# All sixteen row transposes of a unit ahead of its twelve hidden-state products

### What does this kernel compute?

```python
h = jnp.maximum(_layernorm(x), 0.0)                  # (6250, 128)
seq = h[dst].reshape(6250, 32, 128)
def step(carry, x_t):                                # 32 steps
    h, c = carry
    gates = x_t @ w_ih.T + h @ w_hh.T + b            # (n, 512)
    i, f, g, o = jnp.split(gates, 4, axis=-1)
    c = sigmoid(f) * c + sigmoid(i) * tanh(g)
    return (sigmoid(o) * tanh(c), c), None
out = x + h_last @ w_lin.T + b_lin
```

### What was edited?

In a unit after the first step, the transposes of the input and output rows, and the wait for the output bank that stands between them, move ahead of the hidden-state products of cand and forget. The increment of `rows_used` (or `tail_used`) moves with the last transpose. No instruction is added or removed.

```diff
                     rows_in(FORGET)
+                    rows_in(INPUT)
+                    output_bank_free(i, k)
+                    rows_in(OUTPUT).then_inc(tail_used if is_tail else rows_used, 1)
                     if k == sched.width and isinstance(i, int) and i == 0:
                         pe.wait_ge(w_split, 2)
 ...
                     hidden_in(CAND).then_inc(cand_summed, 1)
                     hidden_in(FORGET).then_inc(forget_summed, 1)
-                    rows_in(INPUT)
-                    output_bank_free(i, k)
-                    rows_in(OUTPUT).then_inc(tail_used if is_tail else rows_used, 1)
                     hidden_in(INPUT).then_inc(input_summed, 1)
                     hidden_in(OUTPUT).then_inc(output_summed, 1)
```

### Where does the old version spend its time?

One profiled execution on the slowest core, in us unless ns is written; L12 is line 12 of the kernel. 1 busy time (PEld: TensorE's weight loads), 2 busy tenths in 40 slices (PEclk: granted clock), 3 DMA queues, 4 the chain that ended last, 5 costly groups with the idle time before them and its releaser, 6 DMA issues.

```text
span 1983.6 us, 41254 instructions
## 1 busy us (share of the span) xinstructions
PE 1888.6 (95%) x11166; PEld 1539.5 (78%) x11166; DVE 1366.7 (69%) x2409; ACT 1419.6 (72%) x2549; POOL 1455.4 (73%) x1543
## 2 busy tenths in 40 slices
PE   5899999999999999999999999999999999999998
PEld 2358788888888888787777887777877778877787
DVE  5787667776676676666666666666666666666665
ACT  3686777777777777777777777777777777777775
POOL 6466777777777777777777777777777777777774
PEclk9999999999999999999999999999999999999999
DMA  7666677777767676677766777777777776776776
GB/s 225 211 196 195 211 216 214 214 214 214 214 215 214 215 213 215 214 213 215 215 213 215 214 215 214 214 215 213 216 213 215 214 214 213 214 214 214 215 224 178
DMA packets 152348, 422.09 MB, mean 213 GB/s; under 512 B 33646, under 2 KB 46370, under 8 KB 152228
## 3 DMA queue, kind: packets, MB, share of 16 engines
q0 software_dynamic: 120656, 393.58, 65.0%
q1 hardware_dynamic: 31422, 27.13, 4.4%
q10 hardware_dynamic: 150, 0.27, 0.1%
HBM read 404.84 MB, written 16.02 MB: 212 GB/s over the span
## 4 chain that ended last, share of the span: by engine, by line
POOL 45%; issue 21%; DVE 15%; ACT 9%; PE 8%; POOLq 1%; SPq 1%; DMA 0%; DVEq 0%; ACTq 0%
POOL rows L384 45%; DVE cell L862 4%; ACT cell L621 4%; DVE input_part L847 4%; DVE h_lo L881 4%; ACT ps L615 4%; PE ps L408 2%; PE ps L514 2%; PE ps L526 1%; PE ps L527 1%; PE ps L528 1%; ACT tanh_c L650 1%; DVE ps L855 1%; DVE ps L876 1%; PE ps L468 0%
## 5 line engine op out<-in xcount | busy, mean ns | idle before, releaser
L384 POOL DMA_INDIRECT rows<-gate_table,step_idx x1488 | 1408.1, 946 | 463.2 <-issue 446.5
L514 PE MATMUL ps<-ident,rows 128*128 128x128 f32 x5952 | 790.9, 274 | 48.7 <-DMA rows<-gate_table,step_idx 33.2
L514 PEld LDWEIGHTS ps<-ident,rows 128*128 128x128 f32 x5952 | 682.6, 141 | 198.8 <-issue 87.9
L615 ACT ACTIVATE ps<-ps,bias_cols 128x512 f32<-128x512 f32 (+1 forms) x1235 | 759.7, 637 | 56.6 <-PE ps L528 46.1
L526 PE MATMUL ps<-h_hi,w_hh_hi 128*128 128x512 f32 x1488 | 653.7, 439 | 0.0
L527 PE MATMUL ps<-h_lo,w_hh_hi 128*128 128x512 f32 x1488 | 589.0, 396 | 0.0
L528 PE MATMUL ps<-h_hi,w_hh_lo 128*128 128x512 f32 x1488 | 586.3, 394 | 0.0
L650 ACT ACTIVATE tanh_c<-cell 128x512 f32<-128x512 f32 (+1 forms) x416 | 252.0, 606 | 433.1 <-DVE cell L862 432.6
L876 DVE TENSOR_TENSOR ps<-ps,tanh_c 128x512 f32<-128x512 f32 x372 | 260.3, 700 | 275.4 <-ACT tanh_c L650 275.4
L855 DVE TENSOR_TENSOR ps<-ps,cell 128x512 f32<-128x512 f32 (+1 forms) x403 | 268.6, 666 | 192.5 <-ACT ps L615 192.5
L528 PEld LDWEIGHTS ps<-h_hi,w_hh_lo 128*128 128x128 f32 x1488 | 280.0, 188 | 69.0
(11 more groups left out here) (57 smaller groups left out, 385.0 us busy)
## 6 DMA issues: line engine op xcount, KB each, us to landing
tail_rows<-gate_table SPq DMA_DIRECT2D x3286, 2.0 KB
rows<-gate_table,step_idx POOLq DMA_INDIRECT x1488, 3.7
gate_table<-rows SPq DMA_DIRECT2D x48, 256.0 KB, 2.4
out<-x_sb SPq DMA_DIRECT2D x12, 256.0 KB
x_sb<-x SPq DMA_DIRECT2D x3, 768.0 KB, 9.4
step_idx<-steps SPq DMA_DIRECT2D x32, 24.5 KB
rows<-x,step_idx POOLq DMA_INDIRECT x48, 3.0
x_sb<-x SPq DMA_DIRECT2D x1, 512.0 KB, 5.6
```

Of the source, the lines that this page charges most:

```text
L384: pool.indirect_dma_start(rows[:, slot, j, :], None, table, bass.IndirectOffsetOnAxis(ap=step_idx[:, s, g * TPG + j:g * TPG + j + 1].bitca ...
L514: last = nc.tensor.matmul(ps[:, base + q, j * P:j * P + m], src[:, q * hid:(q + 1) * hid], ident[0:m, 0:m], start=(j == 0), stop=first_ste ...
L615: return nc.scalar.activation(bank, bank, ACT.Sigmoid, bias=bias_cols[:, q:q + 1])
```

### How fast was the old version?

| what | value |
|---|---|
| median of 3 runs | 1986.03 us (1984.12 to 1989.78) |
| profiled execution: its own time / its span | 1985.45 us / 1983.6 us |
| TensorE matmuls busy | 1888.6 us (95%) |
| TensorE weight loads busy | 1539.5 us (78%) |
| GpSimd busy | 1455.4 us (73%) |
| ScalarE busy | 1419.6 us (72%) |
| VectorE busy | 1366.7 us (69%) |
| mean busy share of the DMA queue of the gathers | 65.0% of 16 engines' span |
| chain that ended last, by engine | POOL 45%; issue 21%; DVE 15%; ACT 9%; PE 8% |

### What was expected?

The prediction took GpSimd's gathers to bound the loop, with room on TensorE. It summed 1986 - 1.5 (earlier slot release) + 0.5 (delayed last units) = 1985 us, between 1979 and 1992 us.

### Did it help?

Run time stayed within half a per cent, up by 0.17%.

| | before | after |
|---|---|---|
| median of 20 runs | 1985.52 us (1984.12 to 1989.78) | 1988.97 us (1987.37 to 1990.46) |
| ratio to before | 1 | 1.0017 (95% interval 1.0011 to 1.0023) |
| profiled execution: its own time / its span | 1985.45 / 1983.6 us | 1988.51 / 1986.7 us |

The change costs about 3.4 us, less than 0.2%. The page of the profile after: span, busy time by engine, the chain that ended last, and the groups that moved.

A forecast was written before the change was run, and what follows sets the result against it.

The forecast's parts named there:

- GpSimd bounds the loop, and the change leaves that alone: Whole loop: 48 gathers of 1.26 us take 60.4 us, a step takes 59.98 us; the change touches none of this.
- The stall behind the tail: Unit after the tail: output transposes wait until 1043.33 us instead of about 1041.8 us, some 1.5 us of TensorE stall per step.
- TensorE has 4 us to spare in a step: Each loop step: TensorE needs about 56 us, 4 us less than it gets, so the added stall and later sums fit.
- A gain of 1.5 us from releasing the slots earlier: Early steps, where GpSimd waits for slots: release after sixteen transposes comes about 1.5 us earlier, worth about 1.5 us in all.
- 0.5 us for the delayed last units: End of the program: the last units come later, adding 0.5 us to the total.
- Stretching the loop through ScalarE and VectorE to 2010 us: Strongest way to slower: later cand and forget sums add about 0.8 us a step over 31 steps; slower had chance 0.12.
- Two fewer switches between transposes and products: Each unit on TensorE: two fewer switches between transposes and products give back a little; no size given.

### Why was the prediction right about the loop and wrong about the sign?

The main cause of the loss: in the last step every unit on TensorE also holds a projection, which VectorE must take out of the output bank before the new output rows may go in. The change put the wait for that ahead of all twelve products, and TensorE, which sets the pace there, lost 0.18 us in a full unit away from the tail and 2.00 us in all, of 3.1 us between the two spans. With the new order in the last step alone the kernel took 1988.31 us (1985.41 us for the kernel before beside it), with the same 2.00 us; with the last step in the old order the 2.00 us were gone; with the input rows moved but the output wait left where it was the time was 1985.4 us. A smaller part goes with the stall in the unit behind the tail: with that unit alone in the old order the kernel took 1987.27 us, against 1988.97 us with the whole change.

- **GpSimd bounds the loop, and the change leaves that alone: right.** The last of 1,488 gathers started 0.42 us later than before.
- **The stall behind the tail, where the output rows now wait ahead of all products, 1.5 us per step: right in size.** It is 1.69 us after against 0.32 us before.
- **TensorE has 4 us to spare in a step: too much.** That counted TensorE's own work alone. In the early steps, where TensorE trails behind full slots and no gather is waited for, a step takes as long as the chain through all engines. The same piece of successive steps, in the chain of waits between 340 and 640 us before (first fence) and after (second fence):

```profile
402.95 1.14 ACT ps L615 x2
460.31 1.14 ACT ps L615 x2
```

```profile
409.37 1.75 PE ps L514 x16
...
468.03 1.75 PE ps L514 x16
```

  A step takes 57.36 us before and 58.65 us after, against 59.98 us that the gathers take. So the room was 2.6 us, and half of it was used up, by the stall behind the tail: with that unit in the old order a step takes 57.3 us there. It sufficed: the loop did not get longer. When the wait alone was moved, ahead of the input rows too, an undisturbed step took 58.77 us, hardly more than with the change. But in eleven of 28 steps TensorE's granted clock fell from 1.00 to 0.50 for a while and the step took about 60.3 us; at the end TensorE still trailed the gathers by 6.2 us, and the kernel took 2002.54 us.
- **A gain of 1.5 us from releasing the slots earlier: it did not last.** At 220 us the gathers were 0.7 us ahead of before. At about 230 us GpSimd waited once more for a slot, longer than before (first fence before, second fence after), and was 0.55 us behind:

```profile
230.64 0.95 POOL L384 DMA_INDIRECT rows<-gate_table,step_idx  x1 [0.61 <-issue]
```

```profile
231.19 0.94 POOL L384 DMA_INDIRECT rows<-gate_table,step_idx  x1 [1.82 <-PE ps L514]
```

  The slot is that of the unit behind the tail: the gather starts 0.80 us after its last transposes end, before and after alike. Its output rows wait for the split of `h` in either order, so its release could not come earlier: the split ended at 229.12 us before and at 229.67 us after. With that unit in the old order GpSimd waited 1.83 us at the same gather. Why the split came later after the change was not tested; the early stretches differ in TensorE's clock too (mean granted clock from 160 to 180 us 0.83 before, 1.00 after).

- **0.5 us for the delayed last units: this is the step that failed, in its size.** The runs show 2.00 us in the units of the last step. The prediction priced the end of the program without a row from it. In the last step a projection makes a unit on TensorE 5.45 us long, where the gathers of a unit take 5.0 us, so that nothing of a stall is hidden; and there the same wait stands for another event, VectorE's addition instead of the split of `h`. With 2.00 us in place of 0.5 us and no gain from the release the sum gives 1985.5 + 2.0 = 1987.5 us, against 1988.97 us measured. The remaining 1.4 us is about what the run with the unit behind the tail in the old order gave back (1.7 us). This part is shown less firmly, as the intervals of these runs overlap: the prediction held the stall behind the tail to be hidden by the room in the loop, and ahead of the last step it seems not to be. With the whole change TensorE waits for no rows from 1886 to 1917 us and so has not made the stall up when it enters that step; with that unit in the old order it waits 0.8 us for them, before 0.4 us.
- **Stretching the loop through ScalarE and VectorE to 2010 us: did not happen.** ScalarE's wait for cand sums grew from 8.1 to 42.9 us in all; with only the input rows moved it was 35.3 us, and the kernel took 1985.4 us.
- **Two fewer switches between transposes and products: nothing.** The prediction let them give back a little. A unit that waits for nothing takes 1892.50 - 1887.95 = 4.55 us after, and took 4.54 us.

The time stayed inside the predicted range because both errors are small against it, not because the sum was right. Left open is how the lag of 1.06 us at the first projection splits, since the starts of single profiles differ by nearly as much.

### What carries over to other kernels?

On an engine that works in program order, moving work ahead moves its waits ahead too: look for what the earlier wait now blocks, in each kind of unit, and keep ready work between the producer of a bank and the wait for it. A loop with slack hides such a stall, but the last iterations can carry extra work and another limiting engine; cost them apart. A stall can also cost more than its length, where TensorE's clock falls soon after it: read the granted clock before putting a longer time down to waits. Slack has to be read from a stretch in which no engine waits for the bounding one, over the whole chain, not from the busy time of one engine.

### What did the runs show of the hardware that was not expected?

The mean of the products that come first behind transposes (line 526) is 0.417 us after against 0.439 us before, as there is one per unit in place of two that show 0.48 us in place of 0.40 us. Yet a unit without waits is not shorter (4.55 against 4.54 us): here the longer modelled duration of a matmul is no time of the engine.

With the wait for the output bank moved ahead of all products and no rows moved, TensorE stood still for 2.0 us once a step, and in eleven of 28 steps its granted clock was 0.50, the lower of its two levels (1.2 GHz), soon afterwards: eight transposes took 1.91 us in place of 1.03 us. With the whole change the stall was 1.7 us, and no such fall stands in the loop behind the first 180 us. That is one pair of kernels, not a rule.
